# One block for keys and attention, a third buffer for the second norm's half rows, and gate and up weights loaded singly

## The edit

The body of the first block now stands at the head of the second block's functions, so no boundary lies between them; waits on single semaphores stand where a buffer or a value of the first part is used. The half rows have three buffers for the first sixteen (the third lies where `qr` and later the second gate buffer lie), are normalised up to 7 iterations ahead of the end of their filler instead of 3, and are loaded three ahead. The fillers of slot 30 are spread over more of its iterations. While the first half's down slices stream in, the next half's gate and up slices are issued one by one, at down slices 8, 11, 14 and 17, where before a gate and an up slice went together at 12 and at 16.

```diff
     n = fill_ends(g)[-1]
     if it < 2:
         return 8 * (it + 1)
-    last = slot_keys(g) - (9 if g >= 30 else 2)
+    last = slot_keys(g) - (9 if g == 31 else 2)
     return 16 + (n - 16) * (min(it, last) - 1) // (last - 1)
...
 def apply_step(k):
 
     if k < 12:
-        return 30 + k // 6, fill_end(30 + k // 6, 2 + k % 6) - 3
-    return 31, 24 + k - 12
+        return 30 + k // 6, fill_end(30 + k // 6, 2 + k % 6) - min(7, k + 4)
+    return 31, 23 + 2 * (k - 12)
+
+
+def yrow_no(k):
+
+    return (k % 3, 16 * (k // 3 + 1)) if k < 16 else (k % 2, (96, 80)[k % 2] + 16 * ((k - 16) // 2 + 1))
+
+
+def yrow_free(k):
+
+    return k - 2 if k < 16 else max(k - 1, 16)
 
...
-    yrow = [sb(f"yrow{i}", 1024, F32, (186 + 4 * i) * KB) for i in range(2)]
+    yrow = [sb(f"yrow{i}", 1024, F32, at_kb * KB) for i, at_kb in enumerate((186, 190, 168))]
...
             def residual(w):
                 ob, cb, p = piece(w)
                 r = own_row(ob)
+                if w == 0:
+                    pool.wait_ge(d_gam, 5)
                 pool.wait_ge(pc_in[p], 16 * (w // 3 + 1))
                 pool.tensor_scalar(pc[p][:, :], pc[p][:, :], ra[:, r:r + 1], rb[:, r:r + 1],
                                    ALU.mult, ALU.subtract).then_inc(p_res, 1)
 
-            def gate_up(hf, ich):
+            def gate(hf, ich):
                 c = hf * ICH + ich
                 if c >= 2:
                     pool.wait_ge(t_u, 4 * (c - 1))
-                cols = slice(ich * 256, (ich + 1) * 256)
                 pool.dma_start(out=gbuf[ich % 2].bitcast(FP8)[:, :],
-                               in_=gw[:, cols].rearrange("(dc p) f -> p dc f", p=128)).then_inc(gu_in[ich % 2], 16)
+                               in_=gw[:, ich * 256:(ich + 1) * 256].rearrange("(dc p) f -> p dc f", p=128)
+                               ).then_inc(gu_in[ich % 2], 16)
+
+            def up(hf, ich):
+                c = hf * ICH + ich
+                if c >= 2:
+                    pool.wait_ge(t_u, 4 * (c - 1))
                 pool.dma_start(out=ubuf[ich % 2].bitcast(FP8)[:, :],
-                               in_=uw[:, cols].rearrange("(dc p) f -> p dc f", p=128)).then_inc(gu_in[ich % 2], 16)
+                               in_=uw[:, ich * 256:(ich + 1) * 256].rearrange("(dc p) f -> p dc f", p=128)
+                               ).then_inc(gu_in[ich % 2], 16)
+
+            def gate_up(hf, ich):
+                gate(hf, ich)
+                up(hf, ich)
...
+            pool.wait_ge(t_v, 4 * NT)
             load_wo(0)
             load_wq(4)
             load_wq(5)
...
             pool.wait_ge(t_ring, score_entry(31, 31) + 1)
+            pool.wait_ge(d_apply2, 15)
             gate_up(0, 1)
...
                 for n in range(3, 24):
                     down(hf, n)
-                    if hf == 0 and n in (12, 16):
-                        gate_up(1, (n - 12) // 4)
+
+                    if hf == 0 and n in (8, 14):
+                        gate(1, (n - 8) // 6)
+                    if hf == 0 and n in (11, 17):
+                        up(1, (n - 11) // 6)
...
                     pe.wait_ge(wq_in[g % 2], 16 * (g // 2))
+                if g == 0:
+
+                    pe.wait_ge(a_kr, KVH * NT)
                 for hd in range(2):
...
             q1 = query(1)
             fill(q1, 16)
+
+            pe.wait_ge(d_khat, KVH * NT)
+            pe.wait_ge(a_v, 4 * NT)
             query_sums(0)
             fill(q1, 16)
             for s in range(3):
...
+            dve.wait_ge(d_stat, 4 * NT)
+            dve.wait_ge(d_apply, 4 * NT)
+            dve.tensor_scalar(ra[:, :], rstd[:, :], 1.0, None, ALU.add).then_inc(d_gam, 1)
+            dve.tensor_tensor(rb[:, :], mv[:, :].rearrange("p (r two) -> p r two", two=2)[:, :, 0], rstd[:, :], ALU.mult).then_inc(d_gam, 1)
...
             def second_apply(k):
                 b, h = divmod(k, 2)
-                dve.wait_ge(yr_in[k % 2], 16 * (k // 2 + 1))
+                row, n = yrow_no(k)
+                dve.wait_ge(yr_in[row], n)
                 dve.wait_ge(a_rstd2, 1 if b < 8 else b // 4)
                 src, before = (yn[k % 4], k - 4) if k < 16 else (yn[k % 2], max(k - 2, 15))
                 if before >= 0:
                     dve.wait_ge(t_fill, tp_no(before) + 1)
-                dve.tensor_scalar(src[:, :], yrow[k % 2][:, :], mv2[:, 2 * b:2 * b + 1], rstd2[:, b:b + 1],
+                dve.tensor_scalar(src[:, :], yrow[row][:, :], mv2[:, 2 * b:2 * b + 1], rstd2[:, b:b + 1],
                                   ALU.subtract, ALU.mult).then_inc(d_apply2, 1)
 
             def transposed_out(k):
...
                 e, n, c0 = score_entry(g, s), steps_before(g) + s, col0(s)
                 act.wait_ge(t_ring, e + 1)
+                if n == 0:
+                    act.wait_ge(d_gam, 3)
+                    act.wait_ge(d_apply, 4 * NT)
                 if n >= 4:
                     act.wait_ge(t_av, n - 3)
...
             def load_row(k):
                 b, h = divmod(k, 2)
                 if k == 0:
-                    act.wait_ge(t_fill, q_no(30) + 2)
+                    act.wait_ge(t_fill, q_no(31) + 2)
+                if k == 2:
+
+                    act.wait_ge(d_qh, NSLOT)
                 if k in (0, 16, 24):
 
                     last = (31, 47, 63)[(0, 16, 24).index(k)]
                     for p in range(3):
                         act.wait_ge(x1_out[p], 16 * ((last - p) // 3 + 1))
-                if k >= 2:
-                    act.wait_ge(d_apply2, k - 1)
-                act.dma_start(out=yrow[k % 2][:, :], in_=x1d[b * 128:(b + 1) * 128, h * 1024:(h + 1) * 1024]).then_inc(yr_in[k % 2], 16)
+                row = yrow_no(k)[0]
+                if k >= 3:
+                    act.wait_ge(d_apply2, yrow_free(k))
+                act.dma_start(out=yrow[row][:, :], in_=x1d[b * 128:(b + 1) * 128, h * 1024:(h + 1) * 1024]).then_inc(yr_in[row], 16)
...
-                        if apply_step(k2 - 2) == (g, it - 1):
+                    if (g, it) == (30, Q_STAT + 3):
+                        load_row(2)
+                    for k2 in range(3, 16):
+                        if apply_step(k2 - 3) == (g, it - 1):
                             load_row(k2)
                 weight_inv(g)
             second_std(1)

```

More of the change, by code:

```diff
@@ L313, in tile_of @@
         return NT - 1 - u
+    at = [sb("at0", DC * 512, BF16, 64 * KB), sb("at1", DC * 512, BF16, 112 * KB)]
+    wos = [sb(f"wos{i}", 8 * 512, BF16, (128 + 8 * i) * KB) for i in range(2)]
+    pr = [sb(f"pr{i}", 1024, BF16, (144 + 2 * i) * KB) for i in range(4)]
+    acc = [sb(f"acc{i}", 1024, BF16, (152 + 2 * i) * KB) for i in range(2)]
+    av = sb("av", 1024, F32, 156 * KB)
+    qraw = sb("qraw", 1024, F32, 160 * KB)
+    qsq = sb("qsq", 1024, BF16, 164 * KB)
+    qr = sb("qr", 1024, F32, 168 * KB)
@@ new lines, in _build @@
+    ubuf = [sb(f"ubuf{i}", DC * 256, U8, (164 + 8 * i) * KB) for i in range(2)]
+    fuse_lo = sb("fuse_lo", 32 * 1024, BF16, 0)
+    fuse_hi = sb("fuse_hi", 16 * 1024, BF16, 112 * KB)
+    gact = [sb(f"gact{i}", 512, BF16, (198 + i) * KB) for i in range(2)]
+    dbuf = [sb(f"dbuf{i}", 8 * 512, U8, (186 + 4 * i) * KB) for i in range(3)]
+    dsB = sb("dsB", D, F32, 80 * KB)
+    oc = [sb(f"oc{i}", 512, F32, (88 + 2 * i) * KB) for i in range(6)]
+    ot = [sb(f"ot{i}", 512, F32, (100 + 2 * i) * KB) for i in range(4)]
@@ new lines, in _build, with fuse @@
+    GB = bank[0:2]
+    UB = bank[2:4]
+    def fuse(i):
+        return fuse_lo[:, i * 1024:(i + 1) * 1024] if i < 32 else fuse_hi[:, (i - 32) * 1024:(i - 31) * 1024]
+    xr_in = [semaphore(f"xr_in{i}") for i in range(2)]
+    wo_in = [semaphore(f"wo_in{i}") for i in range(2)]
+    pc_in = [semaphore(f"pc_in{i}") for i in range(3)]
+    yr_in = [semaphore(f"yr_in{i}") for i in range(3)]
+    p_res = semaphore("p_res")
+    wq_out = [semaphore(f"wq_out{i}") for i in range(2)]
+    wq4_out = semaphore("wq4_out")
@@ new lines, in _build @@
+    wo_out = [semaphore(f"wo_out{i}") for i in range(2)]
+    t_fill = semaphore("t_fill")
+    t_ring = semaphore("t_ring")
+    t_av = semaphore("t_av")
+    a_ring = semaphore("a_ring")
+    a_log = semaphore("a_log")
+    a_ln2 = semaphore("a_ln2")
+    a_rstd2 = semaphore("a_rstd2")
+    d_fill = semaphore("d_fill")
+    d_qsq = semaphore("d_qsq")
+    d_qh = semaphore("d_qh")
+    d_mask = semaphore("d_mask")
+    d_sum = semaphore("d_sum")
+    d_av = semaphore("d_av")
+    d_at = semaphore("d_at")
@@ new lines, in _build, with piece @@
+    d_bn2 = semaphore("d_bn2")
+    d_mv2 = semaphore("d_mv2")
+    d_apply2 = semaphore("d_apply2")
+    def piece(w):
+        chunk, k = divmod(w, 16)
+        return 4 * chunk + k % 4, k // 4, w % 3
+    oc_in = [semaphore(f"oc_in{i}") for i in range(6)]
+    ds_in = semaphore("ds_in")
+    dw_in = [semaphore(f"dw_in{i}") for i in range(3)]
+    out_done = [semaphore(f"out_done{i}") for i in range(4)]
+    t_g = semaphore("t_g")
+    t_u = semaphore("t_u")
+    t_dn = semaphore("t_dn")
```

(236 more changed lines are left out.)

354 lines of the change are left out of this document (68 added, 286 removed).

## What the kernel has to compute

```python
def _layernorm(x, axis=-1, eps=1e-5): ...      # (x - mean) / sqrt(var + eps)

def _L0_attn_ref(x, Wq, Wk, Wv, Wo, q_gamma, k_gamma):   # x: (4, 4096, 2048)
    q = (x @ Wq).reshape(b, s, 16, 128)
    k = (x @ Wk).reshape(b, s, 4, 128)
    v = (x @ Wv).reshape(b, s, 4, 128)
    q = _rmsnorm(q, q_gamma)
    k = _rmsnorm(k, k_gamma)
    scores = einsum(q, k) * 128 ** (-0.5)       # causal, 4 query heads share a key head
    return softmax(scores) @ v @ Wo + x

def _L0_ffn_ref(x, ...):                        # weights rounded to float8_e4m3, 2048 -> 6144 -> 2048
    gate = silu((x @ gate_w) * gate_scale)
    up = (x @ up_w) * up_scale
    return ((gate * up) @ down_w) * down_scale

x = x + _L0_attn_ref(_layernorm(x), ...)
x = x + _L0_ffn_ref(_layernorm(x), ...)
```

## The kernel as it stood

| | us |
|---|---|
| times of three runs | 3416.09, 3755.69, 4004.83 |
| the profiled execution, its own time | 3387.84 |
| its span, slowest core | 3386.3 |
| spans of the 8 cores | 3382.0, 3359.6, 3360.0, 3386.3, 3386.0, 3361.0, 3363.1, 3383.7 |
| TensorE (PE) busy | 3254.3 (96%) |
| VectorE (DVE) busy | 1147.8 (34%) |
| ScalarE (ACT) busy | 1005.5 (30%) |
| GpSimd (POOL) busy | 353.3 (10%) |

### Its profile

One profiled execution on the slowest core, in us unless ns is written; L12 is line 12 of the kernel. 1 busy time (PEld: TensorE's weight loads), 2 busy tenths in 40 slices (PEclk: granted clock), 3 DMA queues, 4 the chain that ended last, 5 costly groups with the idle time before them and its releaser, 6 DMA issues.

```text
span 3386.3 us, 44182 instructions; the slowest of 8 cores (3359.6 to 3386.3 us)
## 1 busy us (share of the span) xinstructions
PE 3254.3 (96%) x15808; PEld 1501.4 (44%) x15808; DVE 1147.8 (34%) x1833; ACT 1005.5 (30%) x1195; POOL 353.3 (10%) x286
## 2 busy tenths in 40 slices
PE   5998999999999988999999999989999999999999
PEld 2444444444444433444444444434444444444444
DVE  5562777777777763111211110101211111110111
ACT  2442777788888872000001000000000100010000
POOL 1000012211111101111111000000000000000000
PEclk9999999999999998999999999999999999999999
DMA  9443756622222155567656664895566666654664
GB/s 221 141 154 73 151 146 174 176 88 88 102 86 75 63 103 87 73 57 100 95 49 53 75 44 57 95 100 82 73 39 39 38 38 38 44 38 43 100 96 76
DMA packets 334500, 293.66 MB, mean 87 GB/s; under 512 B 206288, under 2 KB 284496, under 8 KB 321360
## 3 DMA queue, kind: packets, MB, share of 16 engines
q0 software_dynamic: 284320, 146.98, 42.8%
q1 hardware_dynamic: 45360, 127.08, 11.6%
q10 hardware_dynamic: 4608, 16.78, 1.8%
HBM read 483.90 MB, written 54.53 MB: 159 GB/s over the span
## 4 chain that ended last, share of the span: by engine, by line
PE 82%; issue 2%; ACT 2%; DMA 2%; DVE 2%; DVEq 0%; ACTq 0%; POOLq 0%
PE psS L990 20%; PE psS L996 20%; PE psS L1022 9%; PE psS L918 6%; PE psAV L934 6%; PE psF L847 6%; PE psF L864 5%; PE psF L1022 5%; PE psAV L1022 5%; ACT pr L1218 1%; DMA dbuf<-dw 1%; DMA yrow<-x1d 1%; PE psF L878 0%; DVE pr L1073 0%; DVE av L1095 0%
## 5 line engine op out<-in xcount | busy, mean ns | idle before, releaser
L990 PE MATMUL psS<-yT,gbuf 128*128 128x512 bf16 x3072 | 696.5, 380 | 1.0 <-DVE yT L1127 1.0
L996 PE MATMUL psS<-yT,ubuf 128*128 128x512 bf16 x3072 | 694.4, 379 | 0.0
L1218 ACT ACTIVATE pr<-psS,biasC 128x1024 bf16<-128x1024 f32 (+3 forms) x640 | 622.9, 985 | 181.8 <-PE psS L918 161.1
L1281 ACT ACTIVATE gact<-psS,gs_sb 128x512 bf16<-128x512 f32 x192 | 131.9, 687 | 1589.1 <-PE psS L990 1589.1
L990 PEld LDWEIGHTS psS<-yT,gbuf 128*128 128x128 fp8e4 x3072 | 300.7, 98 | 363.2 <-issue 4.0
L996 PEld LDWEIGHTS psS<-yT,ubuf 128*128 128x128 fp8e4 x3072 | 300.6, 98 | 362.4
L1089 DVE TENSOR_TENSOR acc<-acc,pr 128x1024 bf16<-128x1024 bf16 (+3 forms) x544 | 331.0, 608 | 118.8 <-ACT pr L1218 69.1
L918 PE MATMUL psS<-qh,khat 128*128 128x512 bf16 (+3 forms) x1280 | 341.5, 348 | 17.1 <-ACT pr L1218 12.2
L1169 DVE SCALAR_TENSOR_TENSOR fuse_lo<-psS,us_sb,gact 128x512 bf16<-128x512 f32 x128 | 96.1, 751 | 770.8 <-PE psS L996 770.8
L934 PE MATMUL psAV<-pr,vtok 128*128 128x512 bf16 (+3 forms) x1280 | 342.0, 349 | 12.7 <-DVE pr L1073 7.7
L864 PE MATMUL psF<-wos,at 128*128 128x512 bf16 x1024 | 266.8, 379 | 0.0
(11 more groups left out here) (95 smaller groups left out, 2316.2 us busy)
## 6 DMA issues: line engine op xcount, KB each, us to landing
xrow<-x SPq DMA_DIRECT2D x32, 1024.0 KB, 7.4
wqs<-wqd POOLq DMA_DIRECT2D x24, 1024.0 KB, 5.2
wos<-wod POOLq DMA_DIRECT2D x24, 1024.0 KB, 8.0
gbuf<-gw POOLq DMA_DIRECT2D x48, 512.0 KB, 10.2
ubuf<-uw POOLq DMA_DIRECT2D x48, 512.0 KB, 16.7
dbuf<-dw POOLq DMA_DIRECT2D x48, 512.0 KB, 10.4
pc<-x SPq DMA_DIRECT2D x64, 256.0 KB, 3.6
x1d<-pc SPq DMA_DIRECT2D x64, 256.0 KB, 2.4
```

The lines of the kernel that those rows point to most:

```text
L990: mm = pe.matmul(GB[n % 2], gbuf[w].bitcast(FP8)[:, dc * 256 + sub * 128:dc * 256 + (sub + 1) * 128], yT[2 * hf + tc2][:, dc * 512:(dc + 1 ...
L996: mm = pe.matmul(UB[n % 2], ubuf[w].bitcast(FP8)[:, dc * 256 + sub * 128:dc * 256 + (sub + 1) * 128], yT[2 * hf + tc2][:, dc * 512:(dc + 1 ...
L1218: act.activation(out=pair(pr[n % 4][:, :])[:, :, c0:512], in_=pair(psS[e % 2][:, :])[:, :, c0:512], func=AF.Exp, bias=biasC[:, 0:1], scale ...
L1281: act.activation(out=gact[n % 2][:, :], in_=GB[n % 2], func=AF.Silu, scale=gs_sb[:, icg:icg + 1]).then_inc(a_silu, 1)
```

## Forecast, written ahead of the run

TensorE, busy 96% of the span, was taken as the bound, so only its waits at three places and the lower clock after them could be won: 10 + 22 + 13 = 45 us, less 9, gives 3352 us (3330 to 3400, 8 in 10).

## Measured

The edit saved 1.5% of the run time.

| | before | changed |
|---|---|---|
| median of all runs, us | 3585.89 (4 runs) | 3389.12 (4 runs) |
| range, us | 3406.45 to 4004.83 | 3355.16 to 3927.96 |
| the profiled execution, us | 3387.84 | 3355.16 |
| its spans of the 8 cores, us | 3359.6 to 3386.3 | 3338.6 to 3353.3 |

The ratio of the comparable runs is 0.9848, with a 95% interval of 0.9806 to 0.989: faster, and inside 2%. The medians hold runs in which one or both dies ran at a lower clock throughout; ratio, profiles and stages leave those out.

What follows compares the result with a forecast made beforehand.

Steps and rivals of the forecast that it cites:

- the second of its three terms: Slots loading, normalising and transposing the second norm's half rows: third buffer and earlier issue cover each load, winning 22 us.
- A general deduction of 9 us: Taken off the 45 us sum for new small waits and for cores that lose less than the profiled one.
- The boundary: Seam between keys and attention: 7.6 us of sequencer wait and 2.8 us of slower matmuls go, about 10 us.
- the strongest way to a slower kernel: Earlier normalising blocks VectorE on gate-slowed loads, delaying masks and sums; four single loads each delay a dbuf: 3420 us; slower 0.04.
- The down product: First half's down product: with one gate or up load at a time, most of 11.8 + 2.9 us goes, say 13 us.

## Looking back

### Why the prediction was right or wrong

The prediction said 3352 us, a gain of 36 us from the profiled 3387.8 us, inside 2%. The profiled executions went from 3387.84 to 3355.16 us, and the slowest core's span by 33.0 us. The direction held, and so did the sum, but the sum held by luck: two errors of opposite sign lay in it. The step that failed is the second of its three terms. It said that a third buffer and an earlier issue give each half row's load some ten iterations of a slot, that this covers the load, and that 22 us go with it. The slowest core gained 6.6 us there, because a load of 14.21 us was issued only 6.9 us before VectorE asked for it. A general deduction of 9 us, for which nothing shows in these two profiles, hid more than half of what that term was short of.

**The main cause.** The kernel is 33 us faster because three stalls of TensorE on the slowest core are gone or smaller: the meeting of the engines at the block boundary (12.3 us up to the first scores), the wait for the second norm's half rows (6.6 us from there to the first gate matmul), and the wait for one down slice in the first half's down product (14.4 us). All other stretches moved by half a microsecond at most. Each was put back alone: with the block boundary back, the kernel took 0.9929 of the kernel before; with the old two half-row buffers and their order, 0.993; with the paired gate and up loads, 0.9946. The changed kernel's span is 0.990 of the one before, profile against profile.

**The boundary: right.** The forecast was 7.6 us of wait and 2.8 us for matmuls at a lower clock behind it, about 10 us. The first query matmul came 8.4 us earlier and the way to the first scores became 3.9 us shorter. The granted clock shows the second part: 47 query matmuls behind the key stage now took 10.52 us where 48 had taken 13.15 us, and on core 3 TensorE's granted clock from 300 to 345 us was 0.89 in the mean before, a mix of its two levels (1.2 and 2.4 GHz) behind 7.6 us of standing, and 1.00 after, the upper level throughout. With the boundary alone put back, TensorE waited 7.2 us for its sequencer again, and the first scores came 8.3 us later in the median of the cores and 11.9 us later on the slowest.

**The half rows: wrong in size, 22 us forecast, 6.6 us measured on the slowest core and 11 us in the median of the cores.** The forecast gave a load some ten iterations of a slot and never asked how long an iteration is. In the code the first half row is normalised at iteration 8 of slot 30 and the fourth, which takes its buffer, at iteration 16: eight iterations, not ten. In the changed kernel's timeline VectorE starts the first at 1200.56 us and asks for the fourth at 1216.85 - 7.45 = 1209.40 us, so an iteration is 1.1 us, and even ten would be 11 us. The load into the freed buffer is issued at 1202.47 us, 6.9 us before it is asked for. It took 14.21 us. So VectorE still stood 7.45 us. What changed is who pays. Before, with normalising close to its use, TensorE waited 16.3 us for normalised rows. Now it waits for none of them, but VectorE's stand comes back through the sums and ScalarE: TensorE's wait for exponentials grew from 17.0 to 26.4 us, with one piece of 7.5 us. Both kinds together fell from 33.3 to 26.4 us, 6.9 us, which is the 6.6 us that were gained. That VectorE, normalising earlier, is blocked by loads that the first gate transfer slows was named in the forecast as the strongest way to a slower kernel; it came, at a smaller size. With the old rows put back alone, the slowest core had 37.3 us of the two kinds of wait together, against 26.4 us, and took 969.4 us between first scores and first gate matmul, against 958.8.

Why the load is late was tested too. With the first gate and up slices held back until six rows were normalised, the fourth row was there in time on core 0 (no wait, where the same core had stood 5.07 us; its load took at most 6.75 us, where it had taken 12.0 us), and the longest such stretch among the cores was 951.2 us, where it was 954.2 to 958.8 us in the five executions with the slices at their place. A load issued by ScalarE is thus slowed by loads that GpSimd has issued. This fits what the Trainium skill says in "DMA: Bandwidth & Descriptors", section "Issuing engines are not separate DMA queues": transfers started by the scalar, sync or gpsimd engine run on the same 16 DMA engines and interleave. The trace agrees, with these 12.0 us beside the slices against at most 6.75 us without them.

**The down product: right.** The forecast was 13 us of 11.8 + 2.9. The stretch from the first down matmul to the second half's first gate matmul went from 346.1 to 331.7 us, 14.4 us, and no dbuf (the three buffers of down weights) is waited for. A down slice is 13.8 us of work and there are three buffers, so a load has some 27 to 29 us until it is needed (38.38 us of load less 11.8 us of wait before; 37.89 less 9.03 us with the pairs put back). With the single loads the longest dbuf load of the down product is 20.8 to 23.0 us by core, and 20.4 to 25.3 us in a second execution: inside. On every core that waited, in the kernel before and with pairs, it is 32.5 us or more: outside. Pairs put where the single loads stand gave waits on all eight cores and 0.9923; pairs in the old place gave them on four cores. It is the number of slices at once, not their place, that makes a load late.

**The deduction: no such cost in the two profiles compared.** The 9 us set aside for new small waits and for cores that lose less show nowhere there: 12.3 + 6.6 + 14.4 = 33.3 us is already the span's gain of 33.0. Of the three forecast terms only the half rows fell short. In a second execution of the changed kernel, though, four cores waited 1.8 to 5.9 us for an up slice just before the down product, and the slowest took 736.5 us from first gate to first down matmul, where 728 to 730 us are usual. No core of the kernel before had that wait; whether the change brings it is not shown.

**What stays open.** The timed ratio, 0.9848 (0.9806 to 0.989), is about 52 us of gain, and the two profiles show 33 us. The two comparable runs of the kernel before behind it, 3406.45 and 3416.09 us, lie 19 to 28 us above its profiled execution, and on another chip the unchanged kernel ranged from 3383.49 to 3419.65 us. So I read 0.990 as the level. The three kernels with one part put back speak for it too: if the parts add up, their losses make the whole gain only with the changed kernel at 0.990 (an estimate from 0.9929, 0.993 and 0.9946; at 0.985 they would make 2.6% of a gain of 1.5%). But a second set of timed runs was too small to show it, and the unedited changed kernel was not run on the chip of those three.

### What to carry to other kernels

Turn "loads n steps ahead" into microseconds before you count on it: steps times the measured length of a step, against the longest load in the trace and not its median. On an engine that works in order, doing something earlier does not remove a wait for data that comes no sooner; it moves the wait to what stands behind it in that engine's stream. And a wait is to be added up over all engines it can be handed to. With tight buffers, spread large loads singly between the small deadlines: on the cores that waited, two slices of 512 KB together took a 512 KB load from at most 25.3 us to between 32.5 and 39.5 us, and what was paid was the excess over the slack of 27 to 29 us and some 3 us of matmuls at a lower clock behind it.

### What the runs showed of the hardware that was not expected

In the kernel before and in the one with the paired slices put back, the wait for a down slice (dbuf) fell on one core of each pair of cores (0 and 1, 2 and 3, 4 and 5, 6 and 7), and each time on the core that had come later to the feed-forward part. In the kernel before it was cores 0, 3, 4 and 7, whose first gate matmul stood at 1305.4, 1310.8, 1310.8 and 1310.0 us against their neighbours' 1298.8, 1299.7, 1299.8 and 1303.1 us. With the paired slices put back into the changed kernel it was cores 0, 2, 5 and 7, again the later one of each pair. Both cores of a pair issue the same loads, but in the kernel before the longest dbuf load of the down product was 36.0 to 38.7 us on the one and 19.7 to 26.1 us on the other. This is no chance of one execution: in the 27 comparable runs of the kernel before that stood beside the experiments, the spans of the two cores of a pair differ by 14.6 to 25.6 us in every pair, and by 15.7 to 26.8 us with the paired slices put back; with the single loads of the changed kernel they differ by 3.2 to 11.7 us. When the paired slices were moved to where the single loads stand, all eight cores waited, and the difference was 3.7 to 15.8 us. In "HBM Reference", section "Specifications (TRN2)", the Trainium skill states that the two cores of a domain share its bandwidth. That a neighbour's traffic is what lengthens the load fits it, but no run here held one core of a pair still, so it is argued and not shown.

A core that is behind is thus delayed further: of the 26.7 us between the fastest and the slowest core before, 14.6 us arose in the down stage alone. With the single loads the spread of the eight cores fell from 26.7 to 14.7 us.
